# Second products of taps and channels from f32 to f16 parts, and the image normalised on GpSimd

## The diff under test

The weights `wd2`, `wc2` and the hidden values `yd`, `yc` become scaled f16 pairs (high part and rest), and each second product becomes three f16 products. For that ScalarE writes each hidden tile twice (f32 and f16), DVE subtracts, and a DMA makes the copy of `yc` with its halves swapped, which two activations made before. Setup scales four weights in place of two. GpSimd normalises the parts of the image that are not needed at the start, and in one pair of four the rest part of `xcl`; DVE did both.

```diff
@@ SyncE
+            def swap(p):
+                sp.wait_ge(yc_high, p + 1)
+                sp.wait_ge(yc_low, p + 1)
+                for half in range(2):
+                    rows, other = slice(M * half, M * half + M), slice(M - M * half, P - M * half)
+                    sp.dma_start(yc[other, 1], yc[rows, 0]).then_inc(swapped, 16)
...
@@ GpSimd
+            def x_low_quarter(p, q, b, half):
+                pool.wait_ge(xch_done, 2 * p + b + 1)
+                groups = slice(0, BR) if half == 0 else slice(BR, 2 * BR)
+                ins = nc.gpsimd.tensor_tensor(centre(xcl, b)[:, groups], inside(q, b)[:, groups],
+                                              centre(xch, b)[:, groups], ALU.subtract)
+                if half == 1:
+                    ins.then_inc(xcl_done, 1)
...
                 def at_gate():
+                    if last_rows_of is not None and steps[0] == NORMALISE_LAST_AFTER:
+                        pool.wait_ge(lo_done, g + steps[0] - 1 + LO0)
+                        normalise(nc.gpsimd, last_rows_of, PAIRS - 1)
+                    if x_low_of is not None and steps[0] == X_LOW_AFTER:
+                        for quarter in range(4):
+                            pool.wait_ge(lo_done, g + steps[0] - 1 + LO0)
+                            x_low_quarter(x_low_of, x_low_of % PAIRS, quarter // 2, quarter % 2)
+                            steps[0] += 1
                     pool.wait_ge(lo_done, g + steps[0] - 1 + LO0)
                     steps[0] += 1
...
             def ahead(i, q):
-                split_rows(PAIRS * i + q + 2, (q + 2) % PAIRS, IMG * i + STEPS * q + ROWS_AT)
+                g = IMG * i + STEPS * q
+                if q != 1:
+                    image = i if q == 0 else i + 1
+                    pool.wait_ge(gnewton, 4 * image + 4)
+                    pool.wait_ge(lo_done, g + NORMALISE_AT - 1 + LO0)
+                    normalise(nc.gpsimd, image, (q + 2) % PAIRS)
+                if q == 1 and i < B - 1:
+                    split_rows(PAIRS * i + q + 2, (q + 2) % PAIRS, g + ROWS_STATS_AT, PAIRS * i + q + 1)
+                else:
+                    split_rows(PAIRS * i + q + 2, (q + 2) % PAIRS, g + ROWS_AT, None, i if q == 0 else None)
...
@@ ScalarE
             def hidden_d(p):
-                nc.scalar.activation(yd[:], yp[:, 0, :], ACT.Relu, bias=vec[:, 0:1],
-                                     scale=wdescale[:, 0:1]).then_inc(y_done, 1)
+                for out in (hidden(p, 0), yd[:, 0]):
+                    ins = nc.scalar.activation(out, yp[:, 0, :], ACT.Relu, bias=hbias[:, 0:1], scale=hscale[:, 0:1])
+                ins.then_inc(yd_high, 1)
             def hidden_c(p):
-                nc.scalar.activation(yc[:, 0, :], yp[:, 1, :], ACT.Relu, bias=vec[:, 1:2], scale=wdescale[:, 1:2])
-                for half in range(2):
...
+                for out in (hidden(p, 1), yc[:, 0, 0]):
+                    ins = nc.scalar.activation(out, yp[:, 1, :], ACT.Relu, bias=hbias[:, 1:2], scale=hscale[:, 1:2])
+                ins.then_inc(yc_high, 1)
...
@@ DVE
+            def yd_rest(p):
+                dve.wait_ge(yd_high, p + 1)
+                nc.vector.tensor_tensor(yd[:, 1], hidden(p, 0), yd[:, 0], ALU.subtract).then_inc(yd_low, 1)
+            def yc_rest(p):
+                dve.wait_ge(yc_high, p + 1)
+                nc.vector.tensor_tensor(yc[:, 0, 1], hidden(p, 1), yc[:, 0, 0], ALU.subtract).then_inc(yc_low, 1)
...
@@ TensorE
-                    if k == 0:
-                        nc.tensor.matmul(sc[:, h, :], wc2[rows, :], yc[rows, (b + h) % 2, :], start=True, stop=False,
-                                         skip_group_check=True)
+                if k == 0:
+                    for j in range(3):
+                        for h in range(H):
+                            rows = slice(M * h, M * h + M)
+                            nc.tensor.matmul(sc[:, h, :], wc2[rows, (0, 0, 1)[j], :], yc[rows, (b + h) % 2, (0, 1, 0)[j], :],
+                                             start=(j == 0), stop=False, skip_group_check=True)
...
             def tap_products(p):
-                nc.tensor.matmul(yp[:, 0, :], wd2[:], yd[:], start=True, stop=True).then_inc(d_done, 1)
+                for j in range(3):
+                    ins = nc.tensor.matmul(yp[:, 0, :], wd2[:, (0, 0, 1)[j], :], yd[:, (0, 1, 0)[j], :],
+                                           start=(j == 0), stop=(j == 2))
+                ins.then_inc(d_done, 1)
```

More of the change, by code:

```diff
@@ L49 @@
 M_SCALE = 2.0 ** -15
+D_BIAS, C_BIAS = 2.0 ** -18, 2.0 ** -15
+D_FIT, C_FIT = 2.0 ** -5, 2.0 ** -2
 EPS = 1e-5
@@ L55 @@
 DRAIN_AT = 2
-NORMALISE_AT, NORMALISE_LAST_AT = 2, 9
-STATS = {0: 1, 1: 1, 2: 3, 3: 1, 4: 1, 5: 1, 6: 1, 7: 1, 8: 1, 9: 3, 10: 2}
-CHAN_AT, DEV_AT, EPS_AT, ROOT_AT = 11, 16, 1, 2
+NORMALISE_AT, NORMALISE_LAST_AFTER = 2, 6
+STATS = {0: 1, 1: 1, 2: 3, 3: 1, 4: 1, 6: 1, 7: 1, 8: 1, 9: 6}
+CHAN_AT, DEV_AT, EPS_AT, ROOT_AT = 10, 16, 1, 2
 X_HIGH_AT, X_LOW_AT = 3, 9
@@ L63 @@
 M12_AT, HIDDEN_D_AT, TAP_BIAS_AT, HIDDEN_C_AT = 9, 11, 12, 12
-SPLIT_TAPS_AT = 12
+YD_REST_AT, YC_REST_AT = 11, 14
+SPLIT_TAPS_AT = (12, 13, 14, 15)
 CONV_AT = 5
@@ L68 @@
 ROWS_AT = 3
+ROWS_STATS_AT, X_LOW_AFTER = 0, 5
+ROWS_HIGH_STATS_AT = (6, 9, 10, 15)
 XT_SLOTS = 3
@@ L118, in build @@
         wcl = sb("wcl", [P, H, M], F16)
-        wc2 = sb("wc2", [P, P])
-        wd2 = sb("wd2", [P, P])
+        wc2 = sb("wc2", [P, 2, P], F16)
+        wd2 = sb("wd2", [P, 2, P], F16)
         dsel = sb("dsel", [P, 2, TAPS, P], BF16)
@@ L130, in build @@
         vec = sb("vec", [P, 8])
-        wmax = sb("wmax", [P, 3])
+        wmax = sb("wmax", [P, 5])
         wpart = sb("wpart", [P, 2])
-        wmaxall = sb("wmaxall", [P, 3])
-        wexp = sb("wexp", [P, 3])
-        wtmp = sb("wtmp", [P, 3])
+        wmaxall = sb("wmaxall", [P, 5])
+        wexp = sb("wexp", [P, 5])
+        wtmp = sb("wtmp", [P, 5])
         warm = sb("warm", [P, 1])
-        wscale = sb("wscale", [P, 4])
-        wdescale = sb("wdescale", [P, 3])
+        wscale = sb("wscale", [P, 6])
+        wdescale = sb("wdescale", [P, 5])
+        hfit = sb("hfit", [P, 2])
+        hfactor = sb("hfactor", [P, 2])
+        hscale = sb("hscale", [P, 2])
+        hbias = sb("hbias", [P, 2])
         bnst = sb("bnst", [P, H, CHUNKS // H, 6])
@@ L151, in build @@
         rstd = sb("rstd", [P, H])
-        yd = sb("yd", [P, N])
-        yc = sb("yc", [P, 2, N])
+        yd = sb("yd", [P, 2, N], F16)
+        yc = sb("yc", [P, 2, 2, N], F16)
         dsb = sb("dsb", [P, N])
@@ L178, in build, with hidden @@
         ones = spare[:, nD + nC + P:nD + nC + 2 * P]
-        diag = m12[:].rearrange("p a n -> p (a n)").bitcast(F32)[:, 0:2 * P]
+        diag = m12[:].rearrange("p a n -> p (a n)").bitcast(F32)[:, 0:4 * P]
         diag_w = spare2[:, 3 * nR:3 * nR + P]
+        w2raw = [spare[:, nD + nC + (2 + n) * P:nD + nC + (3 + n) * P] for n in range(2)]
+        w2 = (wd2, wc2)
+        def hidden(p, n):
+            return (spare2 if isinstance(p, int) and p == 0 else wstage)[:, n * N:n * N + N]
         def tap_rows(a):
@@ L206, in build @@
         w_loaded = [sem(f"w_loaded{n}") for n in range(3)]
+        w2_loaded = sem("w2_loaded")
         c_loaded = sem("c_loaded")
@@ L216, in build @@
         wd_low = sem("wd_low")
+        hscale_done = sem("hscale_done")
+        w2_high = sem("w2_high")
+        w2_low = sem("w2_low")
         w_high = sem("w_high")
@@ L241, in build @@
         conv_done = sem("conv_done")
-        y_done = sem("y_done")
+        yd_high = sem("yd_high")
+        yd_low = sem("yd_low")
+        yc_high = sem("yc_high")
+        yc_low = sem("yc_low")
+        swapped = sem("swapped")
         d_done = sem("d_done")
@@ L281, in _ @@
             sp.dma_start(wf_c1, w_c1.rearrange("p h m -> p (h m)")).then_inc(w_loaded[1], 16)
+            sp.dma_start(w2raw[0], w_d2).then_inc(w2_loaded, 16)
+            sp.dma_start(w2raw[1], w_c2).then_inc(w2_loaded, 16)
             def load_image(image):
@@ L295, in _ @@
             sp.dma_start(rmix[:], row_mix).then_inc(c_loaded, 16)
+            def swap(p):
[4 more added lines that the diff above has]
+                    sp.dma_start(yc[other, 1], yc[rows, 0]).then_inc(swapped, 16)
+            swap(0)
             sp.wait_ge(w_low, TAPS)
@@ L305, in image @@
                 for q in range(PAIRS):
+                    if not (last and q == PAIRS - 1):
+                        swap(PAIRS * i + q + 1)
                     if last and q == PAIRS - 1:
@@ L333, in row_window_low, with normalise @@
                                      flat(xth[:, q % 2, w])[:, part], ALU.subtract)
+        def normalise(eng, image, q):
+            n = BR - 1 if q == PAIRS - 1 else BR
+            first = q * PR + 1
+            single = {0: 0, PAIRS - 1: R - 1}.get(q)
+            for h in range(H):
+                ins = eng.tensor_scalar(
+                    xn[:, :, q * BR + 1:q * BR + 1 + n, h, 1:1 + COLS],
```

(149 more changed lines are left out.)

11 lines of the change are left out of this document (4 added, 7 removed).

## The computation

```python
yc = relu(einsum('bnhw,mn->bmhw', x, w_c1) + b_c1)     # 256 -> 64 channels
c = einsum('bmhw,nm->bnhw', yc, w_c2) + b_c2            # 64 -> 256
yd = relu(conv3x3(x, w_d1, b_d1))                       # 256 -> 64
d = einsum('bmhw,km->bkhw', yd, w_d2) + b_d2            # 64 -> 9 taps
attn = 1.0 + tanh(d[:, None] + c[:, :, None])
out = einsum('bnkhw,onk->bohw', patches * attn, W)
...
x = x + conv(groupnorm(x))
```

## Baseline

| | |
|---|---|
| time, median of 3 | 2110.14 us (2109.93 to 2110.28) |
| profiled execution: time, span | 2110.65 us, 2108.9 us |
| TensorE matmuls, busy | 2061.3 us (98%) |
| DVE, busy | 1805.4 us (86%) |
| ScalarE (ACT), busy | 1596.7 us (76%) |
| GpSimd (POOL), busy | 699.4 us (33%) |
| chain that ended last, by engine | PE 96%, DVE 3% |
| granted TensorE clock, mean | 0.997 of full |

### One profiled run, no edit

The page is one execution under the profiler, slowest core; times in us unless marked ns, Lnnn a source line. Parts: engine busy times, 40 slices in busy tenths (PEclk is TensorE's granted clock), DMA queues, the critical chain, the costliest instruction groups (busy, mean ns, idle before and its releaser), DMA issues.

```text
span 2108.9 us, 44079 instructions
## 1 busy us (share of the span) xinstructions
PE 2061.3 (98%) x18052; PEld 872.0 (41%) x18052; DVE 1805.4 (86%) x1854; ACT 1596.7 (76%) x2128; POOL 699.4 (33%) x519
## 2 busy tenths in 40 slices
PE   3799999999999999999999999999999999999999
PEld 1344444444444444444444444444444444444444
DVE  7999888988889888898888988889888998787787
ACT  3777877777777777877778777877777777777776
POOL 4533333333333333333333333333333333333200
PEclk9899999999999999999999999999999999999999
DMA  3121013110031110211112111130111300111101
GB/s 154 56 85 41 1 41 121 41 41 28 15 120 41 41 41 21 101 41 41 41 41 81 41 41 41 41 112 11 41 41 41 121 19 24 41 41 41 41 1 61
DMA packets 27913, 107.40 MB, mean 51 GB/s; under 512 B 1984, under 2 KB 2624, under 8 KB 27456
## 3 DMA queue, kind: packets, MB, share of 16 engines
q1 hardware_dynamic: 27280, 104.44, 13.2%
q10 hardware_dynamic: 432, 0.14, 0.0%
HBM read 71.01 MB, written 33.55 MB: 50 GB/s over the span
## 4 chain that ended last, share of the span: by engine, by line
PE 96%; DVE 3%; ACT 0%; POOL 0%; DMA 0%; issue 0%; SPq 0%; DVEq 0%; ACTq 0%
PE acc L939 69%; PE yp L958 12%; PE sc L892 6%; PE sc L888 3%; PE yp L979 2%; PE yp L988 2%; PE yp L939 1%; PE yp L969 0%; DVE bnst L652 0%; PE acc L911 0%; DMA xraw<-in_x_dram 0%; POOL xt L327 0%; PE yp L970 0%; DVE ul L753 0%; DVE xt L327 0%
## 5 line engine op out<-in xcount | busy, mean ns | idle before, releaser
L487 ACT ACTIVATE t<-sc,vec 128x512 f32<-128x512 f32 x1152 | 713.7, 658 | 435.8 <-PE sc L892 306.4
L745 DVE SCALAR_TENSOR_TENSOR u<-t,xn 128x1024 f32<-128x1024 f32 x576 | 703.6, 1222 | 251.0 <-ACT t L487 248.8
L939 PE MATMUL acc<-uh,wh 64*128 64x512 f16 (+1 forms) x4504 | 857.2, 377 | 0.0
L939 PE MATMUL acc<-uh,wl 64*128 64x512 f16 (+1 forms) x4504 | 850.8, 374 | 0.0
L939 PE MATMUL acc<-ul,wh 64*128 64x512 f16 (+1 forms) x4504 | 850.8, 374 | 0.0
L753 DVE TENSOR_TENSOR ul<-u,uh 128x1024 f16<-128x1024 f32 x576 | 706.1, 1226 | 0.0
L494 ACT ACTIVATE uh<-u 128x1024 f16<-128x1024 f32 x576 | 608.9, 1057 | 0.4 <-DVE u L745 0.4
L327 POOL TENSOR_TENSOR xt<-xn 128x528 f32<-128x528 f32 (+1 forms) x244 | 328.5, 1347 | 745.0 <-DVE ul L753 546.0
L332 POOL TENSOR_TENSOR xtl<-xt,xth 128x528 f16<-128x528 f32 (+1 forms) x244 | 351.8, 1442 | 497.3 <-DVE ul L753 483.5
L939 PEld LDWEIGHTS acc<-uh,wh 64*128 64x128 f16 x4504 | 219.1, 94 | 402.3 <-PE acc L939 152.8
L939 PEld LDWEIGHTS acc<-uh,wl 64*128 64x128 f16 x4504 | 220.0, 94 | 261.6 <-issue 0.6
(11 more groups left out here) (106 smaller groups left out, 894.0 us busy)
## 6 DMA issues: line engine op xcount, KB each, us to landing
xraw<-in_x_dram SPq DMA_DIRECT2D x32, 1024.0 KB, 9.0
osb<-in_x_dram SPq DMA_DIRECT2D x32, 1024.0 KB, 5.0
out_dram<-osb SPq DMA_DIRECT2D x31, 1024.0 KB, 4.0
wstage<-in_w_out_dram SPq DMA_DIRECT2D x1, 1280.0 KB, 15.6
osb<-in_w_out_dram SPq DMA_DIRECT2D x1, 1024.0 KB, 17.6
out_dram<-osb SPq DMA_DIRECT2D x2, 512.0 KB, 2.8
uh<-in_w_d_dram SPq DMA_DIRECT2D x1, 576.0 KB, 4.1
dsel<-in_delta_dram SPq DMA_DIRECT2D x1, 576.0 KB, 15.4
```

Source lines behind the costliest of these rows:

```text
L487: nc.scalar.activation(t[:, :, h, :], sc[:, h, :].rearrange("p (r c) -> p r c", c=COLS), ACT.Tanh, bias=vec[:, 2 + h:3 + h]).then_inc(t_do ...
L745: nc.vector.scalar_tensor_tensor(out=u[:, l % 2].rearrange("p (r c) -> p r c", c=COLS), in0=t[:].rearrange("p r h c -> p (r h) c"), scalar ...
L939: ins = nc.tensor.matmul(sum_of(n)[:, m, :].rearrange("p (r c) -> p r c", c=COLS)[:, rows], w[part, k, h, m * P:(m + 1) * P], v[part, l % ...
```

## Measured

Run time stayed within half a per cent, up by 0.3%.

The changed kernel takes 2116.53 us (median of 8, 2115.83 to 2117.41) against 2110.2 us of the kernel before run beside it: ratio 1.003, 95% interval 1.0021 to 1.0039. It is slower, by 6.3 us. The prediction was 2090 us, range 2080 to 2104.

A forecast was written before the change was run, and what follows sets the result against it. The prediction took TensorE's matmul stream alone to set the time from 75 to 2070 us. From 2110 us it took 25 us for shorter products and added 5 us at the start: 2090 us, range 2080 to 2104.

The forecast's parts named there:

- the four steps of lead: From 75 to 2070 us: time taken off TensorE's stream shortens the run if other engines deliver within four steps.
- The price: TensorE's second products: 0.20 us less in each of 64 blocks, 0.39 in each of 32 pairs, together 25 us.
- DVE's 277 us of free time: From 75 to 2070 us: DVE's free time before the change, cited while TensorE was busy 1993.6 of 1995.0 us.
- no fuller: DVE: gives up most of its 808 ns normalisations, takes two subtractions per pair, and so gets no fuller.
- GpSimd's share: GpSimd's added normalising: about 2.8 us per 1024 columns, some 60 times, 170 us, well inside its 1331 us free.
- The forecast of the other side: Late GpSimd row windows delay ScalarE's copies and the tanh: 1 us in 32 pairs, 2122 us; slower given 0.08.
- The start: Before the first scores: more weight scaling, then a wait for two subtractions and a DMA; 5 us lost.

## Looking back

### Why the prediction was wrong

**The main cause: waits between DVE and GpSimd take back the gain.** The prediction took some 25 us off TensorE's stream, *provided the other engines still deliver within the four steps of lead*. That proviso failed. In the changed kernel (2116.5 us) a new subtraction on DVE, for the rest of `yc`, stands between `low` (the `ul` subtraction, which lets GpSimd start) and a cast; GpSimd starts first and the cast waits for it. Moving that subtraction ahead of `low`, in the same step, brought the kernel to 2101.8 us and the cast from 1353 to 418 ns. With the normalising on DVE again as well, it became 2091.4 us. So 25 of the 26.5 us between forecast and result lie in DVE and GpSimd holding each other up, and in GpSimd's slow normalising at the start.

**The price was right.** The sum said 0.79 us a pair; the traces show 0.30 for the tap product and 0.21 for each of the two channel products, 0.72. That is 23 us and not 25.

**The lead was misread.** The outputs run four steps behind the scores, but a score does not have four steps. Its place in PSUM is free only when the tanh of the score before it is done, and that tanh waits for DVE's gate (the product with the image) of the step before. The chain of the changed kernel shows it from 1078 to 1088 us: tanh, gate, `low`, the split of the taps, gate, `low`, subtraction, cast, gate, tanh, score. TensorE takes its instructions in order, so a DVE that is late holds the output products too, whose data are there. DVE's 277 us of free time in 1995 said nothing about this stretch of ten microseconds.

**That DVE would be "no fuller" was wrong.** It lost most of the normalising and is still busier (1741.6 for 1718.1 us between 75 and 2070 us). Instructions that wait count as busy: the cast went from 13.5 to 43.3 us in all and `ul`, with unchanged work, from 706.1 to 732.2 us. These 56 us are more than DVE's whole rise of 30 us (1805.4 to 1835.0 us over the span), so the exchange of work was sized about right and the shut-outs were left out. The Trainium skill (SBUF — State Buffer, "Who interferes with whom") says that a DVE cast in a two-port mode, or a DVE instruction with two inputs in SBUF, and a GpSimd instruction that reads SBUF shut each other out, whichever comes first keeping the ports until it ends. The traces agree for GpSimd's two-input instructions: the cast that started 0.35 us after a 1.48 us GpSimd subtraction took 1.41 us, and the one that started 0.25 us before one took 0.42 us. They do not agree for its normalising, beside which `ul` kept its 1.22 us.

The trace of the kernel before already showed the shut-out. DVE's two `xcl` subtractions of a pair have the same shape, but 35 of the 64 took 1.2 us and 29 took 2.2 us, each of which had started during a GpSimd `xtl`:

```profile
L709 DVE TENSOR_TENSOR xcl<-xn,xch 128x1024 f16<-128x1024 f32 x64 | 104.0, 1667 | 0.0
```

**GpSimd's share was put too low and judged by its total.** The prediction took 2.8 us for an instruction of 1024 columns, 170 us in all, and called that well inside its free time. It is 3.8 us, and about 260 us with the short ones (167.4, 56.1 and 37.7 us). The total did not hurt. What hurt is that a GpSimd behind its gates runs at any time, also when DVE needs the ports: putting the normalising back on DVE took 0.87 us off the way from the middle of an image's first pair to that of its second (65.04 to 64.17 us), and 4.45 us off the stretch after the first tap product of the run.

**The forecast of the other side named the right engine, and its way held only at the start.** It had GpSimd's row windows come late and hold up ScalarE's copies, and so the tanh, by 1 us in each of 32 pairs. That happened once: at 88 us a copy had waited 3.8 us for a window that GpSimd made after 8 us of normalising. In the whole changed kernel these copies waited 4.0 us for GpSimd; the loss in the later pairs went through DVE.

**The start was put at 5 us and is 7.2.** 4.4 us come before the first tap product (50.3 for 45.9 us). There TensorE stood for 2.5 us until the first `yd` subtraction was done, which took 2.21 us beside a 2.19 us GpSimd instruction. The other 1.9 us were lost before, where more weights are scaled, and where the mean granted clock from 33 to 46 us, a mix of the levels 1.2 and 2.4 GHz, was 0.87 of 2.4 GHz (1.00 before the change); TensorE had been busy for 1.55 us of the 3 us from 33 to 36 us (3.00 before). How much each of these makes was not separated. The other 2.8 us come between the first and the second tap product of the run: without GpSimd's normalising that stretch is 57.11 us, shorter than the 58.78 before the change.

**That 2091.4 us lies so near the forecast is partly chance.** It is a kernel that normalises on DVE, and two errors offset each other in it: it takes about 22 us off behind the second tap product, not 25, and that product comes 2.5 us later than before the change (107.2 for 104.7 us), not 5.

### What to carry to other kernels

Where two engines get in each other's way, the order of two short instructions can be worth more than the work they hold: place each instruction that can be shut out right behind the one that releases the other engine, and not one later (that alone was worth 14.7 us of 2116.5 here). Equal instructions that take two different times in a trace are a sign that one engine shuts out another. Read the lead of a pipeline at its narrowest buffer and not at its longest queue. Before work moves to an engine that has free time, look at how long one instruction holds it and what it will run into once it has lost its step.

### What the runs showed of the hardware

- GpSimd's `tensor_scalar` with two per-partition operands took 3.8 us for 1024 columns of f32, 3.7 ns a column, more per column than its two-input subtraction (1.2 us for 528, 2.3 ns where it ran undisturbed). DVE took 0.8 us for the same. The Trainium skill (GPSIMD Engine Reference, "Engine selection") has one-input operations on GpSimd at roughly line rate; this measurement says otherwise.
- What shut DVE out here were GpSimd's two-input instructions. Its `tensor_scalar` did not: DVE's two-input `ul` took 1.22 us beside it, as alone. The other way round it was held up: its 64-column form took 0.58 us alone and up to 1.78 us when it started during a two-input DVE subtraction.
- The cost of an instruction that is shut out is not bounded by its own length: the 0.42 us cast waited about 1 us, and the first subtraction of `yd` took 2.21 us for 0.69. The profile shows neither as a wait.
